# Sending the attention's row maxima to DRAM and back on GpSimd's queue instead of SyncE's

### Which function is being tuned?

```python
scores = jnp.einsum('bhcid,bhcjd->bhcij', q_c, k_c)      # q: layer norm of x; k, v: ctx
scores = jnp.where(valid[None, None], scores, big_neg)   # |i - j| <= 128
probs = jax.nn.softmax(scores, axis=-1)                  # subtracts the maximum of each row
out = jnp.einsum('bhcij,bhcjd->bhcid', probs, v_c)
x = x + out                                              # in the kernel's order of work
```

### What was edited?

The store and the load of the maxima, which SyncE issued among its other transfers, are issued by GpSimd, the load right behind the store's completion. In GpSimd's order they stand before and after the copy of the values (`pool_values`) and before the last part of the query split (`pool_low`). Everything that SyncE still issues keeps its order.

```diff
-        def sp_max_store(sp, n, half):
-
-            sp.wait_ge(tm_out, 2 * n + half + 1)
-            sp.sem_inc(seen, 1)
-            sp.dma_start(m_rows[half], mT[:, half]).then_inc(mw, 16)
-
-        def sp_max_load(sp, n, p, half):
-
-            sp.wait_ge(mw, 32 * n + 16 * half + 16)
-            sp.sem_inc(seen, 1)
-            sp.dma_start(qst[KS:KM, p, half * HH:(half + 1) * HH],
-                         m_rows[half].rearrange("(s h) t -> s h t", s=3)).then_inc(m_in[half], 16)
+        def pool_max(pool, n, p, half):
+
+            pool.wait_ge(tm_out, 2 * n + half + 1)
+            pool.sem_inc(taken, 1)
+            pool.dma_start(m_rows[half], mT[:, half]).then_inc(mw, 16)
+            pool.wait_ge(mw, 32 * n + 16 * half + 16)
+            pool.sem_inc(taken, 1)
+            pool.dma_start(qst[KS:KM, p, half * HH:(half + 1) * HH],
+                           m_rows[half].rearrange("(s h) t -> s h t", s=3)).then_inc(m_in[half], 16)
 
         def sp_step(sp, n, i, p):
-            sp_max_store(sp, n, 1)
             if has(n + 2):
                 sp_store_q(sp, n + 2)
-            sp_max_load(sp, n, p, 1)
             if has(n + 1):
                 sp.wait_ge(va_ready, n + 1)
                 sp.sem_inc(seen, 1)
...
                 sp_stack_k(sp, n + 2, p, 0)
                 sp_stack_q(sp, n + 2, p, 0)
-            if has(n + 1):
-                sp_max_store(sp, n + 1, 0)
-                sp_max_load(sp, n + 1, 1 - p, 0)
             if has(n + 2):
                 sp.wait_ge(st_done, G * n + G)
                 sp.sem_inc(seen, 1)
...
-                sp_max_store(sp, 0, 0)
-                sp_max_load(sp, 0, 0, 0)
                 steps(sp, lambda *a: sp_step(sp, *a))
...
                 pool_values(pool, 0, 0)
+                pool_max(pool, 0, 0, 0)
 
                 def step(n, i, p):
+                    pool_max(pool, n, p, 1)
                     if has(n + 1):
                         pool_values(pool, n + 1, 1 - p)
+                        pool_max(pool, n + 1, 1 - p, 0)
                     if has(n + LEAD):
                         pool_low(pool, n + LEAD)
```

### What did one profiled run look like?

The page is one execution under the profiler, slowest core; times in us unless marked ns, Lnnn a source line. Parts: engine busy times, 40 slices in busy tenths (PEclk is TensorE's granted clock), DMA queues, the critical chain, the costliest instruction groups (busy, mean ns, idle before and its releaser), DMA issues. The chain is left out here.

```text
span 1496.4 us, 24286 instructions
## 1 busy us (share of the span) xinstructions
PE 1199.0 (80%) x6422; PEld 843.1 (56%) x6423; DVE 848.3 (57%) x2033; ACT 411.2 (27%) x755; POOL 475.4 (32%) x446
## 2 busy tenths in 40 slices
PE   4988406999999985489888988987857999999960
PEld 3777204666666663255555555554856777777750
DVE  2556664888888885456656666653483222222217
ACT  1444002222222221134343433433201333233220
POOL 0455432666565664100000000000002444444520
PEclk8999758999999997599999999998556999999995
DMA  4565311111111001254445355421200111111219
GB/s 142 176 216 197 113 42 44 43 43 42 42 37 26 21 0 35 79 122 89 116 108 122 89 123 116 115 67 59 84 0 28 62 60 63 63 63 56 66 55 325
DMA packets 90422, 125.36 MB, mean 84 GB/s; under 512 B 10529, under 2 KB 71842, under 8 KB 90386
## 3 DMA queue, kind: packets, MB, share of 16 engines
q1 hardware_dynamic: 69778, 79.56, 20.4%
q0 software_dynamic: 11008, 32.52, 6.4%
q10 hardware_dynamic: 9600, 12.85, 2.9%
HBM read 86.72 MB, written 38.17 MB: 83 GB/s over the span
## 5 line engine op out<-in xcount | busy, mean ns | idle before, releaser
L1191 DVE TENSOR_REDUCE c_negmax<-c_ps_s 128x2 f32<-128x512 f32 x256 | 165.1, 685 | 108.8 <-PE c_ps_s L1287 107.2
L1159 ACT ACTIVATE c_probs<-c_ps_t 128x1024 f32<-128x1024 f32 x128 | 131.1, 1024 | 202.9 <-PE c_ps_t L1301 202.9
L1798 PE MATMUL e_ps_h<-w,e_xT 128*128 x576 | 185.1, 465 | 1.5 <-ACT e_xT L1718 1.5
L896 PE MATMUL f_ps_h<-guT,b_qT 128*128 128x352 f32 x512 | 163.3, 474 | 3.8 <-ACT b_qT L743 3.7
L1299 PE MATMUL c_ps_t<-c_qst,c_kst 99*128 99x256 bf16 x512 | 97.4, 284 | 52.1 <-DMA c_qst<-m_rows 45.6
L1314 PE MATMUL c_ps_o<-c_probs,c_va 128*32 128x256 f32 x1024 | 134.1, 400 | 0.1
L1798 PEld LDWEIGHTS e_ps_h<-w,e_xT 128*128 128x128 f32 x576 | 104.8, 192 | 49.1 <-issue 4.0
L896 PEld LDWEIGHTS f_ps_h<-guT,b_qT 128*128 128x128 f32 x512 | 97.5, 195 | 58.3 <-issue 9.7
L1692 POOL DMA_INDIRECT e_x<-x3n,e_idx x72 | 70.0, 973 | 168.4 <-DVE e_idx L1758 163.5
L907 PE MATMUL f_ps_d<-dnT,f_hqT 128*128 128x256 f32 (+1 forms) x384 | 97.3, 396 | 19.2 <-DVE x L814 17.3
L1758 DVE COPY e_idx<-token 128x1 int32 (+1 forms) x72 | 11.0, 154 | 171.7 <-PE e_ps_x L1787 171.4
(11 more groups left out here) (281 smaller groups left out, 2106.5 us busy)
## 6 DMA issues: line engine op xcount, KB each, us to landing
o_y<-expert_out SPq DMA_DIRECT2D x32, 256.0 KB, 4.8
k_parts<-a_kp POOLq DMA_DIRECT2D x16, 384.0 KB, 3.0
c_kst<-k_parts SPq DMA_DIRECT2D x32, 192.0 KB
q_parts<-c_qp SPq DMA_DIRECT2D x16, 384.0 KB, 8.8
c_qst<-q_parts SPq DMA_DIRECT2D x32, 192.0 KB
w<-in_L_ffn_w_dram ACTq DMA_DIRECT2D x8, 704.0 KB, 6.9
a_x<-in_x_dram SPq DMA_DIRECT2D x16, 256.0 KB, 3.9
a_ctx<-in_ctx_dram SPq DMA_DIRECT2D x16, 256.0 KB, 4.7
```

Of the source, the lines that this page charges most:

```text
L896: a = nc.tensor.matmul(ps_h[:, q, 0:HALF], qT[:, p, t, c], k.guT[:, c, q * HALF:(q + 1) * HALF], start=(c == 0), stop=(c == CH - 1))
L1159: nc.scalar.activation(probs[:, g % 2], ps_t[:].rearrange("p h (t s) -> p h t s", t=TT), ACT.Exp).then_inc(exp_done, 1)
L1191: nc.vector.tensor_reduce(negmax[:, h], ps_s[:, j].rearrange("p (t s) -> p t s", t=TT), X, ALU.max, negate=True).then_inc(max_done, 1)
L1798: m = nc.tensor.matmul(ps_h[:, p, q, 0:EF], xT[:, p, c], w1[:, bass.ds(off + (c * 2 * EF + q * EF), EF)], start=(c == 0), stop=(c == CH - 1))
```

### What were the times without the change?

| | before |
|---|---|
| time, median of 3 runs | 1502.39 us |
| profiled execution, its own time | 1498.12 us |
| its span in the trace | 1496.4 us |
| TensorE busy (PE), whole span | 1199.0 us, 80% |
| VectorE busy / ScalarE busy / GpSimd busy | 848.3 / 411.2 / 475.4 us |
| the attention stage (about 615 to 1030 us): PE busy | 357.88 us of 415 |
| VectorE / ScalarE / GpSimd busy in it | 252.21 / 163.50 / 28.00 us |
| granted TensorE clock, mean of the stage | 0.92 |
| granted TensorE clock, 700 to 708 us / 720 to 725 us | 1.00 / 0.50 |
| share of time that the 16 DMA engines are busy in the stage | 0.43 |

### What did the forecast say?

TensorE sets the attention stage's time, mostly waiting for maxima (45.6 us). Second-half waits 35 to 40 us, less a few, plus perhaps 15 of clock, some reappearing as other waits: 43 us off 1502.4, 1459 us, range 1436 to 1486.

### Did it help?

New time over old: 1.0408, so slower.

The changed kernel takes 1562.64 us (median of 4, 1555.84 to 1569.07) against 1501.93 us for the kernel before on the same chip (median of 4): a ratio of 1.0408, with a 95% interval of 1.0362 to 1.0454. It is slower by about 61 us, where 43 us less were forecast. The profiled execution has a span of 1567.4 us.

The account below looks back on a forecast made before the run.

Parts of the forecast that it names:

- each also costs clock: TensorE, attention stage: matmuls take 0.61 us a pair after a wait against 0.39; perhaps 15 us in all given back.
- The wait at head 8: TensorE's wait for the second half's maxima, 3.96 us idle in the step shown; forecast to nearly go.
- GpSimd's own waiting: Attention stage: GpSimd is idle most of the stage, so its waiting for the transfers was to cost nothing.
- One term of the sum: Second half's maxima: some 16 waits of about 2.5 us saved, 35 to 40 us, less a few for the first half.
- about 6 us for a trip on GpSimd's queue: Store and load of a half's maxima on GpSimd's queue should together take about 6 us.
- a larger transfer that lands 3.0 us after issue: Basis for the trip's time: GpSimd's queue lands a far larger transfer 3.0 us after issue.
- the first half's wait would stay at 1 to 3 us: TensorE's wait for the first half's maxima, 1.68 us before, was to keep 1 to 3 us.
- frees the stack loads from waiting for the maxima: Stack loads of the next but one sequence no longer wait behind the two small transfers; no size given.
- this trip for near 5 us: Store and load of the first half's maxima were taken to need near 5 us already before the change.
- The way to the slower side: GpSimd's transfers share DMA engines with stacks, need 5 us each; both halves wait 3 to 5 us; about 1520 us; slower 0.08.

### Why was the prediction wrong?

**The main cause.** The forecast was 1459 us, faster; the kernel became 4.1% slower, 1562.6 against 1501.9 us. What made it slower is that the load of the first half's maxima lost its place ahead of large transfers. On SyncE's queue that load (12 KB) was issued ahead of the six stack loads of the second half (768 KB counted as the issues count them), because SyncE would not issue these before it. On GpSimd's queue nothing holds the stack loads back any more: they are issued at 777.12, the maxima's load at 778.85, and TensorE gets the maxima only at 786.98. It waits 5.9 to 7.9 us for them in each of 14 steps, where it waited at most 2.0 us before. With the first half's store and load alone put back on SyncE's queue, the loss fell from 4.1% to 1.2%; with the second half's alone put back it stayed at 3.6%. With the stack loads cut to an eighth in both kernels it was 0.8% (1443.3 against 1431.6 us), and TensorE's waits for maxima were 9.5 us instead of 105.6.

**What was right.** TensorE sets the time of this stage, the waits for the maxima are its main idle time, and each also costs clock: the granted clock fell from 0.93 to 0.85 in the window from 700 to 800 us, and TensorE's busy time grew by 14.6 us over the span. The wait at head 8 did go, as forecast, though for another reason, which is told below; that part of the forecast came true by luck. GpSimd's own waiting shows in no wait of TensorE: it waits 1.4 us for the query stacks, against 1.5 before, and not at all for the values. One term of the sum was somewhat large: it took 16 waits of 2.5 us at head 8, and the trace of the kernel before has 14 there, 33.6 us in all.

**The step that failed first: about 6 us for a trip on GpSimd's queue.** It was taken from a larger transfer that lands 3.0 us after issue in another stage. The DMA engines were even busier there (0.53 to 0.65 of the time between 37 and 150 us, against 0.43 in the attention stage), so that share was no guide to what a small transfer would meet. Alone, a trip on this queue is shorter than forecast: store to load 2.2 us, landing about 2 us later. In the company of stack loads the store took up to 4.0 us and the load up to 8.0 us in the changed kernel, a trip of 12.3 us at head 0 (774.68 to 786.98). A queue of its own did not keep the small transfers clear of the large ones. The Trainium skill says what the queues share in "DMA: Bandwidth & Descriptors", section "Issuing engines are not separate DMA queues": transfers started by different engines run on the same 16 DMA engines and interleave. By that, the trace agrees: the second half's trip took 11.9 us on GpSimd's queue, with the first half's back on SyncE's, against 11.3 us when it stood behind the stack loads in one queue. The store alone did gain by its own queue (6.7 against 9.6 us until the load went), and the load lost more than that (5.2 against 1.8 us).

**The second step: the first half's wait would stay at 1 to 3 us.** The forecast saw that the change frees the stack loads from waiting for the maxima, and counted it as a gain. It was the loss. "Store, load, then the stacks" on one queue was a priority, and the issue times of the kernel before show it: load at 703.96, stacks from 704.51, maxima at TensorE by 705.79. The forecast took this trip for near 5 us before the change; in that step it was 6.5 us. How sharp the order is shows the kernel with the first half's load on ScalarE's queue: issued at most 0.3 us behind the first stack load it took 1.8 to 2.1 us, issued 0.7 us behind it 5.1 and 6.0 us, and 1.5 or 1.6 us behind it 6.9 to 7.4 us. The way to the slower side that the forecast named, transfers slowed by sharing the DMA engines, was the right one, but it got a chance of 8% and 3 to 5 us for each half, where the one wait is 7.4 us on average.

**Why the wait at head 8 went, and why this is no gain of the move.** In the changed kernel the stack loads finish while TensorE stands idle at head 0, so the second half's trip starts after them. When the idle time at head 0 was removed, by letting the stack loads wait for the first half's maxima, the wait came back at head 8 with 6 us a step, and the kernel stayed 3.8% slower. With stack loads of full size, at least one of the two trips met large transfers in every order that was run, the kernel before included (9.6 us from store to load).

**How much is GpSimd's queue itself.** Little that can be shown. Without company it costs 0.8 us more from store to load than SyncE's (2.2 against 1.4 us). For the load in company, issued 1.4 to 1.6 us behind the first stack load, it was 7.4 to 8.1 us on GpSimd's queue and 6.9 to 7.4 us on ScalarE's. With only the first half's load on ScalarE's queue the loss was 1.8% instead of 4.1%, but from the tenth step on it left just ahead of the stack loads or at most 0.3 us behind the first of them and took 2 us, so the gain is not the queue's alone. With the stack loads cut to an eighth, 11.7 us (0.8%) of loss were left, and 7.2 of the 9.5 us of waits in it were at head 8, where the store on GpSimd's queue stood behind the query parts' store and the context load. No run kept both halves' transfers on GpSimd's queue at their old places in the order of issue, which would price the queue by itself; that stays open.

**What in the shared part holds the small transfer.** The packets in the trace give one lead. Counted per microsecond in the changed kernel:

```
us    GpSimd's queue              SyncE's queue, 4096 B packets (number, mean ns)
773                               14, 421
774                               15, 176
775   10 of the store's 12        13, 161
776                               12, 160
777   the last 2                   5, 159
778                                3, 181
...
781                               66, 234
782                               36, 513
783   1 of the load's 3           14, 401
784                               14, 197
785   1                            9, 223
786   the last                    11, 162
```

From 774 to 776 SyncE's queue moves 12 to 15 packets of 160 to 176 ns in a microsecond, the work of about two DMA engines (13 x 0.16 = 2.1). The stack loads end in a tail on few engines. Ten of the store's twelve packets pass at once, and two come when the tail ends. The Trainium skill has a rule for such a tail in "DMA: Bandwidth & Descriptors", section "Why a DMA increments its semaphore by 16 and not by 1": the number of DMA engines that share a transfer is the largest, up to 16, that divides the slowest dimension of both sides. By it the stack loads with three and two copies (of the keys) or parts (of the queries) would use three and two engines; the packet rate agrees, but no run here changed their number, so this is an inference. The same page, section "Queues, rings and completion order", says that a DMA engine alternates between the queues packet by packet. By that rule alone a small transfer should lose little, and the 8.1 us of the changed kernel, and the 6.0 us with this load on ScalarE's queue, do not look like it. Whether the load was held at the engines or before them stays open. Its first data packet passed 4.3 us after its issue (783.12) and the other two 2.2 and 3.0 us after that one, where the load at 793.42, alone, had all three through within 2.3 us of its issue.

### What carries over to other kernels?

A small transfer on the critical path is fast when nothing large is in flight, and another queue does not buy that: order of issue does, down to a few tenths of a microsecond here. Before moving a transfer off a shared queue, list which transfers its wait was holding back, since they will start earlier, and look whether they now meet it. Price a small transfer from one of its own kind in the same stage, with the landing times both alone and in company, and not by the share of time that the DMA engines are busy.

### What did the runs show of the hardware that was not expected?

- The 12 KB load lands in 2.0 us alone and in up to 8.0 us beside 768 KB of stack loads of another queue. From ScalarE's queue it reached TensorE 1.8 us after issue when issued 0.3 us behind the first of them, and 5.1 us after issue when issued 0.7 us behind it.
- A store and a load on GpSimd's queue cost about 0.8 us more than on SyncE's until the load can go (2.2 against 1.4 us, both without company), and GpSimd is busy 0.53 and 0.51 us with issuing them. So its busy time does contain the issuing of transfers: 64 more instructions and 33.0 us more (508.4 against 475.4).
- A 12 KB store on GpSimd's queue took 3.4 to 6.6 us until its load could go when SyncE had issued a 384 KB store 0.6 to 2.4 us ahead of it and a 256 KB load close to it, with the stack loads cut to an eighth.
- With the waits gone TensorE's granted clock between 700 and 900 us is 1.00 with either queue (stack loads cut to an eighth); it was 0.93 in the kernel before and 0.85 in the changed one.
